# Reordering two VectorE operations in the first strip's windows and one ScalarE centre in the third stage of a fused convolution block

### Which function is being tuned?

```python
def _gn(v, G=32, eps=1e-5): ...            # group norm of x, no affine part

def conv_ref(x, fft_filter, w_in, w_dw, w_out):   # x: (2, 384, 256, 256), f32, P = 8
    t = jnp.einsum('bchw,oc->bohw', x, w_in)
    tp = t.reshape(b, hid, hb, P, wb, P)
    tf = jnp.fft.rfft2(tp, axes=(3, 5))
    tf = tf * fft_filter[None, :, None, :, None, :]
    tp = jnp.fft.irfft2(tf, s=(P, P), axes=(3, 5))
    t = tp.reshape(b, hid, h, w)
    t = jax.lax.conv_general_dilated(t, w_dw, (1, 1), 'SAME', feature_group_count=hid, ...)   # 3x3 depthwise
    x1, x2 = (t[:, :hid // 2], t[:, hid // 2:])
    g = jax.nn.gelu(x1, approximate=False) * x2
    return jnp.einsum('bchw,oc->bohw', g, w_out)

out = x + conv_ref(_gn(x), fft_filter, w_in, w_dw, w_out)
```

### Which lines change?

In the ScalarE program, the stage of window 2 makes the centre of tile 1 (`c1`) in the slot where the fourth tap product (`m[3]`) stood, and `m[3]` in the next slot. In the VectorE program, the gating product of tile 2 stands behind the first of the remaining tap operations of tile 1 in window 1; window 0 has no such operations on VectorE, since TensorE sums its tile 1, so the entry for it moves nothing. In the stage of window 1, the low part of g2 of window 0 is put in behind the first operation of the window instead of ahead of it; together with the later insertion of `late` (the gating product of tiles 0 and 1 of window 0) at place 1, the order "low part, late product, first operation" becomes "first operation, late product, low part".

```diff
@@ scalar engine, order of tasks in the stages of windows 2 to 7 @@
                 else:
+                    fourth, c1 = (c1, m[3]) if w == DMA_WINDOWS.start else (m[3], c1)
                     between = (
                         (m[0], l1, m[1][:1], m[1][1:], []),
                         (c0, [], m[2][:1], m[2][1:], []),
-                        (m[3], c1, g2nd[:1], g2nd[1:], []),
+                        (fourth, c1, g2nd[:1], g2nd[1:], []),
                         (h0 + h1, h2, l2, g0[:1], g0[1:]),
                     )
@@ vector engine, order of operations @@
                 if w < NW - 3:
                     most, b, products = window(w)
-                    ops = most + products[:1] + b + products[1:]
+                    behind = {0: 2, 1: 1}.get(w, 0)
+                    ops = most + b[:behind] + products[:1] + b[behind:] + products[1:]
...
                 elif w == 1:
-                    ops[0:0] = rests[:1]
+                    ops[1:1] = rests[:1]
                     ops[4:4] = rests[1:]
```

### Where does the old version spend its time?

One profiled execution on the slowest core, in us unless ns is written; L12 is line 12 of the kernel. 1 busy time (PEld: TensorE's weight loads), 2 busy tenths in 40 slices (PEclk: granted clock), 3 DMA queues, 4 the chain that ended last, 5 costly groups with the idle time before them and its releaser, 6 DMA issues.

```text
span 897.9 us, 10202 instructions; the slowest of 8 cores (892.3 to 897.9 us)
## 1 busy us (share of the span) xinstructions
PE 630.7 (70%) x3689; PEld 576.6 (64%) x3689; DVE 796.9 (89%) x953; ACT 433.2 (48%) x760; POOL 76.1 (8%) x83
## 2 busy tenths in 40 slices
PE   0255500000029369798988999999999999999997
PEld 0155400000029267798988999999999999998555
DVE  4688999887898957899999999999999999999994
ACT  0033310000014224647767778678689678776432
POOL 0000000000000000020321120120020110210001
PEclk9986555555559759899999999999999999999998
DMA  8999999999999900064799898897897897897908
GB/s 266 329 332 337 335 341 333 345 339 338 340 338 338 330 38 2 18 101 72 162 179 133 182 239 192 201 241 195 202 241 191 207 234 190 194 199 212 258 0 228
DMA packets 60918, 200.92 MB, mean 224 GB/s; under 512 B 27764, under 2 KB 30916, under 8 KB 53188
## 3 DMA queue, kind: packets, MB, share of 16 engines
q1 hardware_dynamic: 42772, 151.70, 50.3%
q0 software_dynamic: 18096, 48.57, 30.5%
HBM read 149.72 MB, written 25.36 MB: 195 GB/s over the span
## 4 chain that ended last, share of the span: by engine, by line
PE 48%; DMA 26%; DVE 19%; issue 4%; ACT 2%; SPq 1%; POOL 0%; DVEq 0%; ACTq 0%
DMA t_buf<-in_x_all 24%; PE ps L841 9%; DVE y L1387 8%; PE ps L751 6%; DVE acc L1489 5%; PE ps L774 5%; PE ps L899 5%; PE ps L775 5%; PE ps L776 5%; PE ps L872 2%; PE ps L873 2%; PE ps L874 2%; PE ps L875 2%; PE ps L876 2%; DMA acc<-tmp 2%
## 5 line engine op out<-in xcount | busy, mean ns | idle before, releaser
L1489 DVE SCALAR_TENSOR_TENSOR acc<-t_buf,taps,acc 128x2032 f32<-128x2032 f32 (+5 forms) x208 | 377.6, 1821 | 5.2 <-ACT acc L1102 1.9
L1387 DVE BATCH_NORM_STATS2 y<-t_buf 128x6 f32<-128x488 f32 x384 | 225.4, 654 | 52.2 <-DMA t_buf<-in_x_all 51.6
L751 PEld LDWEIGHTS ps<-dft_s,xt 128*128 128x128 f32 x822 | 124.8, 215 | 8.2 <-DMA xt<-in_x_px 3.2
L751 PE MATMUL ps<-dft_s,xt 128*128 128x128 f32 x822 | 128.3, 299 | 2.1 <-DMA xt<-in_x_px 2.1
L774 PE MATMUL ps<-wi_hi,bx_hi 128*128 128x384 f32 x345 | 126.5, 367 | 1.5 <-DVE tf L1445 1.3
L841 PE MATMUL ps<-dftt_s,tf 128*128 128x128 f32 (+1 forms) x816 | 109.1, 280 | 15.4 <-DVE tf L1445 15.4
L841 PEld LDWEIGHTS ps<-dftt_s,tf 128*128 128x128 f32 x816 | 105.6, 195 | 18.8 <-DVE tf L1445 18.6
L775 PE MATMUL ps<-wi_lo,bx_hi 128*128 128x384 f32 x345 | 116.5, 338 | 0.0
L776 PE MATMUL ps<-wi_hi,bx_lo 128*128 128x384 f32 x345 | 116.4, 337 | 0.0
L719 PE MATMUL ps<-st,tmp 128*128 128x3 f32 x4 | 1.2, 363 | 137.6 <-DVE st L1416 133.7
L1445 DVE TENSOR_TENSOR tf<-ps,fil 128x384 f32<-128x384 f32 x137 | 75.0, 551 | 19.0 <-PE ps L776 18.8
(11 more groups left out here) (127 smaller groups left out, 949.1 us busy)
## 6 DMA issues: line engine op xcount, KB each, us to landing
t_buf<-in_x_all SPq DMA_DIRECT2D x94, 976.0 KB, 15.4
xt<-in_x_px SPq DMA_DIRECT2D x68, 384.0 KB, 6.9
y<-in_x_own POOLq DMA_DIRECT2D x18, 1024.0 KB, 11.7
out<-y SPq DMA_DIRECT2D x18, 1024.0 KB, 5.9
tmp<-tmp POOLq DMA_DIRECT2D x12, 1024.0 KB, 8.1
acc<-tmp POOLq DMA_DIRECT2D x12, 1024.0 KB, 8.8
t_buf<-in_x_all SPq DMA_DIRECT2D x8, 244.0 KB, 13.2
y<-in_x_own POOLq DMA_DIRECT2D x3, 600.0 KB, 14.1
```

The costliest lines, as they stand in the source:

```text
L751: mm = nc.tensor.matmul(dft_bank(n)[:, k * P:(k + 1) * P], xt[:, u % XRING, q, k * P:(k + 1) * P], dft_s[:], start=(k == 0), stop=(k == KT ...
L1387: ins = nc.vector.bn_stats(bnst[:, at:at + 6], ring[:, n % RING, i * BN:(i + 1) * BN])
L1489: nc.vector.scalar_tensor_tensor(dst, src, weight, dst, ALU.mult, ALU.add).then_inc(tap[k], 1)
```

### How long did it take before?

| | |
|---|---|
| time, median of 3 | 907.58 us (906.72 to 908.75) |
| the profiled execution's own time | 899.7 us |
| its span, slowest core (core 4) | 897.9 us |
| spans of the 8 cores | 892.3 to 897.9 us |
| busy, share of the span: PE (TensorE) | 630.7 us, 70% |
| DVE (VectorE) | 796.9 us, 89% |
| ACT (ScalarE) | 433.2 us, 48% |
| POOL (GpSimd) | 76.1 us, 8% |
| chain that ended last | PE 48%, DMA 26%, DVE 19%, issue 4%, ACT 2% |

### What was expected?

VectorE was taken to bound the kernel where the change acts, TensorE close behind. Terms of 0.5, 1.4 and 1.7 us sum to 3.6 us at most; three quarters, 2.7 us, gives 904.9 us, range 902.8 to 907.9.

### Faster or slower?

The edit hardly moved the run time (-0.32%).

| | before | changed |
|---|---|---|
| time, median | 907.58 us | 904.82 us |
| ratio, with its 95% interval | | 0.9968 (0.9954 to 0.9981) |
| span of the profiled execution, slowest core | 897.9 us | 900.9 us |
| spans of the 8 cores | 892.3 to 897.9 us | 887.6 to 900.9 us |
| busy on the slowest core: TensorE / VectorE / ScalarE | 630.7 / 796.9 / 433.2 us | 640.6 / 797.4 / 434.8 us |

A forecast was written before the change was run, and what follows sets the result against it.

The forecast's parts named there:

- three quarters: Share of the summed 3.6 us expected to reach the end, 2.7 us, since TensorE and VectorE both pace 560 to 860 us.
- The centre, forecast at 1.7 us: Strip three: made in ScalarE's 5.37 us idle time before the DMA sum, it removes VectorE's wait of 1.7 us.
- the forecast's way to the slower side: TensorE sets the pace from 410 us, VectorE's gain becomes waits, the early centre delays evacuations by 2.2 us: 908.2 us.
- The product behind a tap, forecast at 1.4 us: Window 1, product of L1504: a tap fills VectorE's wait of 1.4 us for the gelu, gaining 1.4 us.
- The low part behind the first operation of window 1, forecast at 0.5 us: Window 0's low part of g2: its 1.0 us wait goes, the product of L1501 waits about 0.4 us; 0.5 us counted.
- What VectorE wins can return as waits for TensorE.: From 560 to 860 us both engines are nearly full, so the gain passes only if TensorE starts its work earlier too.

### Why was the prediction right, and where a term was mis-sized?

**The main cause.** The kernel became faster, from 907.58 to 904.82 us (ratio 0.9968, 0.9954 to 0.9981), mainly because in the third stage (that of window 2) ScalarE makes the second centre, the centre tap of tile 1, before it stands still for a DMA sum, instead of after it. VectorE had waited 1.7 us for that centre on core 4; the stretch from window 2's first VectorE operation to its first gating product fell from 48.06 to 46.11 us (median of the cores). With this part of the change alone the ratio was 0.9977 (0.9961 to 0.9994), 2.1 us by the ratio, and both VectorE moves without it gave 0.9993 (0.9978 to 1.0007), which is no difference that can be told from none; the whole change beside them gave 0.9956 (0.9940 to 0.9973).

**That the forecast total was right.** It was 3.6 us at most, of which three quarters should reach the end, 2.7 us, giving 904.9 us. The stretches shortened by 3.55 us together and the time by 2.8 us. That the two totals agree within 0.1 us is luck. A second measurement of the same pair on another occasion gave 0.9956 (0.9940 to 0.9973), or 4.0 us, so the three quarters are not confirmed as a number: the two intervals allow all of it to pass. And the first measurement of the changed kernel appears to be set by cores whose clock was low early in the convolution (0.79 to 0.81), on which the forecast did not count; whether the kernel before had such cores there is not on record.

**The centre, forecast at 1.7 us.** Right, and slightly small: 1.95 us over the cores. The forecast read it off the idle time of ScalarE (5.37 us before a DMA landed) and saw that 2.2 us of other work fit into it without delaying what came behind. It did not see that ScalarE's standing also held TensorE for about 2.1 us behind it, a gap that the change closes. With the centre directly ahead of the tap product in the same slot, so that ScalarE's stand and TensorE's gap remained, the stretch still fell to 46.48 us, and the time fell no less (0.9958, 0.9940 to 0.9975). So it was VectorE's wait that cost; the gap cost about 0.4 us in the median, and that through the clock: on the cores where the clock did not fall behind the gap the stretch was 46.08 to 46.12 us, on the others 46.36 to 46.88 us. The gain and the closed gap also speak against the forecast's way to the slower side, a centre that delays evacuations and ends at 908.2 us.

**The product behind a tap, forecast at 1.4 us.** Right at its place: window 1's stretch fell from 43.56 to 42.16 us, and to 42.13 us with this move alone. It did not hold on the two cores with the low clock: there the product still waited 1.65 us for the gelu and the stretch was 46.80 us. Its passing to the end was not shown: this move alone gave 0.9994 (0.9980 to 1.0008).

**The low part behind the first operation of window 1, forecast at 0.5 us.** Mis-sized: 0.2 us. The wait of 1.0 us went, and the product of window 0 that now comes ahead of the low part waited 0.5 us for the gelu. That much the forecast had (it named about 0.4 us and counted 0.5 us for the difference). What it put at nothing is that an operation of VectorE often starts before the one ahead has ended, and does so less in the new order: from the start of that product to the start of the operation behind it took 0.95 us instead of 0.82 us, and with smaller changes at its neighbours 0.24 us was lost in all (core 4). The stretch fell from 8.56 to 8.36 us only. Alone, the move gave 0.9999 (0.9987 to 1.0011).

**"What VectorE wins can return as waits for TensorE."** In the waits themselves it did not: on core 4 VectorE waited 1.0 us for mixed pairs in window 2 before and after, and in the first pair of profiles windows 4 to 7 kept their lengths. TensorE's clock is a way to lose or win as much that the forecast did not have. Ahead of window 3 TensorE stands 3.10 us, waiting for VectorE. In the profiles that had this wait or one of 3.0 us, the granted clock fell at it to 0.50, that is 1.2 of 2.4 GHz, on 47 of 67 cores; there window 3 took 65.9 to 67.4 us, elsewhere 64.5 or 64.6 us. With 16 spare matmuls put into the wait it fell on none of 8, against 6 of 8 in the changed kernel beside it, which shows that the idle time is the cause. On how many cores it falls varies between executions of one kernel: 7 and 3 of 8 in two of the kernel before, 3 and 6 of 8 in two of the changed one. So it is not shown that VectorE's moves bring it on, though with the two moves alone it fell on all 8. The Trainium skill, "TensorE: Matmul & The Clock Gate", section "What's actually happening", says that a gate passes half or all of the clock pulses by how busy TensorE has recently been, and that the number of matmuls that run at the low level differs between runs of one kernel. The traces agree: the clock was 1.00 on one core and 0.54 on another in the 3.5 us behind equal waits.

**What stays open.** Whether VectorE's own moves give the 1.5 us at the end that their stretches show, or less, is not settled: the interval of both together, 0.9978 to 1.0007, reaches from 2.0 us faster to 0.6 us slower. The size of the centre's own part at the end is open too: with it alone the slowest core's time fell by 2.1 us by the ratio, the mean of the cores' spans by 0.9 us (898.2 to 897.4 us), and added to the two VectorE moves it took that mean from 893.9 to 890.8 us. VectorE's waits for the centre in window 5, where nothing was changed, come and go meanwhile: 2 of 8 cores in one execution of the changed kernel and 8 of 8, up to 2.1 us, in the other, where window 5 took 65.4 us against 64.8 in the kernel before. Nor is it shown why the clock fell on more cores in some orders than in others; single executions of one kernel differ as much (7 of 8 and 3 of 8 for the kernel before).

### What carries over to other kernels?

An engine that runs in program order and stands before a DMA hides work behind it that others need: list what stands behind such a wait, and put first what needs nothing from the DMA. Price a reordering by the wait that it removes less the wait that it makes, and look one operation further than the one that moved. When two engines are both near full, check the gain against stretches inside the trace as well as the total: a term of 1.4 us can be plain in its stretch and not be told from nothing at the end. And look for the same stall elsewhere: the centre behind the DMA wait, repaired in window 2, stood in the same order in windows 3 to 7 and made VectorE wait there as well.

### What did the hardware show that was not expected?

A single wait of 3.0 to 3.10 us in a TensorE stream that is otherwise full was followed or accompanied by half the clock on 47 of 67 cores (a mean of 0.54 in the 3.5 us behind it on the core shown), and the next window was 1.4 to 2.9 us longer there. It went with shorter gaps too: in the kernels with the late centre, and in the one with the centre directly ahead of the tap product, TensorE's gap of 1.63 to 2.81 us in window 2 had the clock at 0.50 from within 1.5 us of its end on 32 of 48 cores, the shortest such gap being 1.80 us, while gaps of 2.78 us on two other cores had none; a wait of 1.74 us ahead of window 3 had none on 5 cores. Filling the long wait with spare matmuls kept the clock up on all 8 cores and gained no time that the timed executions show (890.9 against 890.8 us in the mean of the cores). VectorE then waited up to 0.81 us for a centre in window 4 and up to 0.84 us in window 7.
